# An order of steps behind causal attention: the first pair's choice of experts and the last pair's correlation

## The chip, the cores and the metric

The kernel runs on one NeuronCore of a Trainium2 chip. The metric is the device time of one execution in microseconds (us). Three timed executions of the kernel before took 415.69, 417.39 and 417.79 us, median 417.39; one more was profiled.

## What is computed

A decoder of two layers on `x` of 4 sequences by 256 rows by 128 columns, with a context of the same size. The first layer is a state-space step, a cross attention and a recurrent cell. The second is causal attention, attention by autocorrelation, and a mixture of experts. Each part is normalised and added to `x`. What matters here are the last two, cut from the reference:

```python
corr = irfft(rfft(Q) * conj(rfft(K)))            # Q from x, K and V from the context
top_vals, top_idx = top_k(corr, 5)               # the 5 best delays of each row
w = softmax(top_vals)
out = sum over i of w[i] * V rolled by top_idx[i]
x = x + out @ wo

g = sigmoid(xf @ gate_w.T)                       # 16 experts
topv, topi = top_k(g, 4)
combine = zeros_like(g); combine[topi] = topv / sum(topv)
h = silu(xf @ e_win) * (xf @ e_vin) * combine    # each expert
x = x + silu(xf @ ws_in) * (xf @ vs_in) @ ws_out + sum over experts of h @ e_wout
```

## The kernel before

The four sequences are worked in pairs, 512 rows each: pair 0 (sequences 0 and 1, "the first pair") is ahead of pair 1 ("the last pair") by a whole part. While pair 1 is still in the autocorrelation, pair 0 is already in the experts. One list, `LORDER` (line 408), gives the order of steps; each engine's program walks through the same list and issues its own share of every step, so the list is the order of the work on TensorE, VectorE and ScalarE at once. `LORDER` is `AORDER` (attention, with pair 0's autocorrelation woven in) and behind it `EORDER` (lines 401 to 407), the stretch of this change. A step is `(name, pair, chunk)`.

Steps of pair 1's autocorrelation, in the order in which each needs the one ahead of it:

- `rows5`: VectorE normalises the rows (L1231). `turn5`: TensorE transposes them (L473), ScalarE copies them out (L968).
- `queries`: TensorE projects (L529), ScalarE copies (L968).
- `spectra`: TensorE multiplies by the Fourier matrix (L875, 8 matmuls), VectorE forms the product with the context's spectrum (L1557 to L1563) and signals `prod_ready`.
- `delays`: TensorE turns it back (L884, L885, 8 matmuls), VectorE finds the best delays (L1569 to L1578).
- `weights`: ScalarE takes the exponent (L1175), VectorE forms weights and a rolling matrix (L1582 to L1588) and signals `mbd_ready`.
- `mix`: TensorE (L893) waits for `mbd_ready`; ScalarE copies (L1182). `out5`: TensorE multiplies (L902, 16 matmuls), VectorE adds to `x` (L1239) and takes the statistics (L1222 to L1225), GpSimd the root (L1650, L1651).
- `rows6`, `turn6`, `logits`: the same for the experts' input and the 16 logits (L911), of which ScalarE takes the exponent (L1186).

Steps of pair 0's experts:

- `choose`: VectorE finds the four best of 16 experts for each row and splits their weights into three bfloat16 parts (L1598 to L1616, 20 instructions on small tiles); it signals `comb_ready`.
- `choice`: TensorE waits for `comb_ready` and transposes these weights (L929, 4 matmuls); VectorE copies them to `combT` (L1620).
- `up c`, c = 0 to 8: two projections on TensorE (L917 into ScalarE's PSUM banks, L919 into VectorE's, 2 matmuls each in the trace), SiLU on ScalarE (L1193), product on VectorE (L1625). Chunk 8 is the shared expert.
- `weigh c`, c = 0 to 7: TensorE spreads the turned weights of a chunk over its columns (L923, one matmul), VectorE multiplies the product of `up c` by them (L1631).
- `down`: TensorE's last projection of a sequence (L937), VectorE adds it to `x` (L1239).

What holds the steps apart beside the data: TensorE writes to eight PSUM banks, four that ScalarE empties and four that VectorE empties, each set taken in turn. A bank is written again when the use four places before has been read:

```python
def vec_bank(key):
    n = for_vec.add(key)
    if n >= 4:
        pe.wait_ge(vec_free, n - 3)
    return pbank(for_vec, key)
```

ScalarE's SiLU has two buffers, so it waits until VectorE has read the product of the `up` two before. All waits are for counts that rise in the order of the list.

Of the kernel before, what the change touches and what calls it, by code (L numbers as in the profile page):

```python
# [92 lines left out]
def decoder(nc, io):  # L93
    ctx = ExitStack()
    with ctx:
# [302 lines left out]
            if 12 <= n < 19:  # L398
                AORDER.append((("turn5", "spectra", "weights", "out5", "rows6", "turn6", "logits")[n - 12], 0, 0))

        EORDER = [("rows5", 1, 0), ("up", 0, 8), ("turn5", 1, 0), ("up", 0, 0), ("queries", 1, 0), ("up", 0, 1), ("spectra", 1, 0)]
        EORDER += [("up", 0, 2), ("choose", 0, 0), ("delays", 1, 0), ("up", 0, 3), ("weights", 1, 0), ("up", 0, 4), ("choice", 0, 0), ("mix", 1, 0), ("up", 0, 5)]
        EORDER += [("out5", 1, 0), ("up", 0, 6), ("weigh", 0, 0), ("rows6", 1, 0), ("up", 0, 7)] + [("weigh", 0, c) for c in (1, 2, 3)]
        EORDER += [("turn6", 1, 0)] + [("weigh", 0, c) for c in (4, 5, 6, 7)] + [("logits", 1, 0), ("up", 1, 8), ("choose", 1, 0), ("down", 0, 0)]
        EORDER += [("up", 1, 0), ("down", 0, 1), ("up", 1, 1), ("choice", 1, 0), ("up", 1, 2)]
        EORDER += [step for c in range(3, 8) for step in (("weigh", 1, c - 3), ("up", 1, c))]
        EORDER += [("weigh", 1, c) for c in (5, 6, 7)] + [("down", 1, 2), ("down", 1, 3)]
        LORDER = AORDER + EORDER
# [1320 lines left out]
def program(nc, arrays):  # L1729

    io = {}
    for name, a in arrays.items():
        io[name] = nc.dram_tensor("in_" + name, a.shape, mybir.dt.from_np(a.dtype), kind="ExternalInput").ap()
    for name in ("x", "ctx"):
        io[name] = io[name].rearrange("b (h p) d -> p (b h) d", p=P)
    out = nc.dram_tensor("out_rows", (B, S, D), F32, kind="ExternalOutput").ap()
    io["out"] = out.rearrange("b (h p) d -> p (b h) d", p=P)
    decoder(nc, io)
# [98 lines left out]
```

## Time and profile before

| | us |
|---|---|
| median of three runs (lowest, highest) | 417.39 (415.69, 417.79) |
| the profiled execution, its own time | 416.31 |
| its span from the first to the last instruction | 414.5 |
| TensorE busy (87% of the span) | 360.6 |
| VectorE busy (61%) | 252.3 |
| ScalarE busy (54%) | 223.6 |
| mean granted clock of TensorE, share of 2.4 GHz | 0.955 |

Times inside the profile count from the first instruction. A busy share is a mean over all stages; which engine sets the pace is read stage by stage, from the idle time ahead of an instruction and from what released it.

### The profile page before, as it was taken

How to read it: one execution, taken by the hardware profiler on the slowest of the kernel's cores; microseconds unless marked ns; L12 is line 12 of the kernel's file. 1: busy time of each engine (PE TensorE's matmuls, PEld its weight loads, DVE VectorE, ACT ScalarE, POOL GpSimd, SP SyncE). 2: the span in 40 equal slices, each digit the busy share in tenths (PEclk: the TensorE clock that was granted, in tenths of full speed). 3: DMA queues.
4: the chain of work that ended last, by engine and by line, in shares of the span. 5: the costliest groups of instructions: out<-in, count | busy, mean ns of one | idle time of the engine just before them, and what ended most of it. 6: DMA issues, size and time to landing. Idle time of an engine off the chain costs nothing.

```text
span 414.5 us, 8334 instructions
## 1 busy us (share of the span) xinstructions
PE 360.6 (87%) x3250; PEld 224.5 (54%) x3250; DVE 252.3 (61%) x659; ACT 223.6 (54%) x441; POOL 85.6 (21%) x127
## 2 busy tenths in 40 slices
PE   2849769879899999899989798899978888699997
PEld 1436346546567556656647644355545655347637
DVE  4958694876685634543534477656884555876361
ACT  2376446995748685676534634398765333422120
POOL 4300444024622623080102111110200020010000
PEclk9968988999999999999999998899999889988999
DMA  7400000000004000000004000000000000000000
GB/s 250 190 1 2 0 1 2 0 2 3 0 2 153 8 0 2 2 0 2 3 2 172 0 2 1 2 3 2 3 3 3 2 0 0 2 1 3 24 0 25
DMA packets 4949, 8.99 MB, mean 22 GB/s; under 512 B 432, under 2 KB 3632, under 8 KB 4656
## 3 DMA queue, kind: packets, MB, share of 16 engines
q1 hardware_dynamic: 4912, 8.48, 6.0%
q8 instruction: 26, 0.43, 0.4%
q14 instruction: 11, 0.09, 0.1%
HBM read 7.95 MB, written 0.52 MB: 20 GB/s over the span
## 4 chain that ended last, share of the span: by engine, by line
PE 63%; DVE 17%; ACT 13%; issue 3%; DMA 2%; SPq 0%; POOL 0%; DVEq 0%; ACTq 0%
PE ps L520 6%; PE ps L650 5%; PE ps L937 4%; PE ps L917 4%; PE ps L662 4%; PE ps L495 4%; PE ps L919 4%; PE ps L730 2%; DMA cx<-in_ctx 2%; PE ps L673 2%; PE ps L834 2%; DVE regA L1325 2%; ACT regB L1095 2%; PE ps L510 2%; PE ps L483 2%
## 5 line engine op out<-in xcount | busy, mean ns | idle before, releaser
L1095 ACT ACTIVATE regA<-ps,shift,rnk 128x256 f32<-128x256 f32 x80 | 38.2, 574 | 8.8 <-PE ps L650 8.8
L1665 POOL TENSOR_TENSOR rnk<-ssq,half 128x8 f32<-128x8 f32 x24 | 40.4, 1685 | 2.0
L1525 DVE TENSOR_REDUCE regA<-ps 128x6 f32<-128x768 f32 (+1 forms) x36 | 30.6, 865 | 13.5 <-PE ps L806 13.5
L1149 ACT ACTIVATE regA<-ps 128x384 f32<-128x384 f32 x64 | 27.4, 494 | 15.2 <-PE ps L810 15.2
L1650 POOL TENSOR_SCALAR rtmp<-mv 128x2 f32<-128x2 f32 x24 | 6.2, 258 | 121.6 <-DVE mv L1225 121.3
L1193 ACT ACTIVATE regA<-ps 128x512 f32<-128x512 f32 x18 | 10.8, 597 | 37.3 <-PE ps L917 37.2
L968 ACT ACTIVATE regA<-ps 128x256 f32<-128x256 f32 (+2 forms) x44 | 20.8, 507 | 12.5 <-PE ps L835 9.4
L1095 ACT ACTIVATE regB<-ps,shift,rnk 128x256 f32<-128x256 f32 x48 | 23.3, 577 | 2.9 <-PE ps L650 2.8
L1625 DVE TENSOR_TENSOR regA<-regA,ps 128x512 f32<-128x512 f32 x18 | 12.4, 686 | 17.0 <-PE ps L919 17.0
L473 PE MATMUL ps<-w_k,urow 128*128 128x128 f32 x40 | 8.9, 327 | 14.0 <-DMA w_k<-in_k 7.4
L917 PE MATMUL ps<-uT,regB 128*128 128x512 f32 x36 | 20.4, 650 | 0.0
L919 PE MATMUL ps<-uT,regB 128*128 128x512 f32 x36 | 20.4, 650 | 0.0
L1412 DVE RECIPROCAL regA<-ps 128x256 f32<-128x256 f32 x8 | 14.1, 1757 | 9.4 <-PE ps L662 9.4
L1276 DVE TENSOR_TENSOR regA<-ps,regA 128x256 f32<-128x256 f32 x16 | 6.8, 422 | 20.3 <-PE ps L520 16.2
L650 PE MATMUL ps<-regA 64*128 64x256 f32 x128 | 17.2, 386 | 1.9 <-ACT regB L994 1.3
L937 PEld LDWEIGHTS ps<-regB,regA 128*128 128x128 f32 x144 | 17.5, 201 | 2.0 <-issue 1.5
L650 PE MATMUL ps<-regA,regB 64*128 64x256 f32 x128 | 18.1, 402 | 0.0
L1651 POOL TENSOR_TENSOR rstd<-rtmp,half 128x2 f32<-128x2 f32 x24 | 17.4, 725 | 2.0
L968 ACT ACTIVATE regB<-ps 128x512 f32<-128x512 f32 (+1 forms) x25 | 11.8, 498 | 11.0 <-PE ps L546 4.8
L495 PE MATMUL ps<-w_x,uT 128*128 128x512 f32 x32 | 17.1, 666 | 0.6 <-DVE uT L1404 0.6
L937 PE MATMUL ps<-regB,regA 128*128 128x128 f32 x144 | 17.6, 284 | 0.0
L1239 DVE TENSOR_TENSOR x<-x,ps 128x256 f32<-128x256 f32 x16 | 6.6, 412 | 17.8 <-PE ps L937 9.8
(292 smaller groups left out, 889.2 us busy)
## 6 DMA issues: line engine op xcount, KB each, us to landing
regB<-in_e SPq DMA_DIRECT2D x1, 1736.0 KB, 6.7
w_x<-in_xw SPq DMA_DIRECT2D x1, 1219.0 KB, 10.5
w_l<-in_l SPq DMA_DIRECT2D x1, 773.0 KB, 10.9
regA<-in_h SPq DMA_DIRECT2D x1, 544.0 KB, 5.0
w_m<-in_m SPq DMA_DIRECT2D x1, 530.0 KB, 6.5
w_f<-in_f SPq DMA_DIRECT2D x1, 514.5 KB, 9.8
x<-in_x SPq DMA_DIRECT2D x2, 256.0 KB, 3.1
cx<-in_ctx SPq DMA_DIRECT2D x1, 512.0 KB, 8.0
```

Source lines behind the costliest of these rows:

```text
L495: pe.matmul(t, (uT[0] if s else cnT)[:, tile // 2, tile % 2 * P:(tile % 2 + 1) * P], w, start=True, stop=True)\
L520: last = pe.matmul(t[32 * g:32 * g + 32, :], of[:, at:at + 32], pT[4 * c + g][:, kt, :], start=(kt == 0), stop=(kt == 3))
L650: last = pe.matmul(banks[r][:, kt % 2 * 256:(kt % 2 + 1) * 256], keys[rows, :], qT[rows, c, at:at + S], start=True, stop=True)
L917: pe.matmul(t, w1, uT[0][:, 2 * p:2 * p + 2, :], start=True, stop=True).then_inc(act_full, 1)
L919: pe.matmul(t, w3, uT[0][:, 2 * p:2 * p + 2, :], start=True, stop=True).then_inc(vec_full, 1)
L937: last = pe.matmul(t[:, hf * P:(hf + 1) * P], hid[:, k, at:at + P], G["w_out"][:, k * P:(k + 1) * P], start=(k == 8), stop=(k == 7))
L968: act.activation(dst, src, ACT.Copy, scale=scale).then_inc(act_free, 1)
L1095: last = act.activation(pT[n % XH][:, 2 * v + kt, :], scores[:, kt, :], ACT.Exp, bias=shift[:, 1:2], scale=rnk[:, v, 2 * b + kt, n % XH:n ...
L1149: act.activation(pT1[:, (b - LAG) % 3, key[2], :], pbank(for_act, ("col", *key), 3 * P), ACT.Exp, scale=1.0 / 11.3125)\
L1525: last = vec.tensor_reduce(mx[:, b % 2, i, heads, :], scores[:, :, 0:3 * P].rearrange("p g (m k) -> p g m k", m=3), AX.X, ALU.max)
L1651: pool.tensor_tensor(dst, tmp, half[:, 0:n], ALU.pow).then_inc(done, 1)
L1665: pool.tensor_tensor(rnk[:, s, tile, :], ssq[:, s, tile, :], half[:, 0:XH], ALU.pow).then_inc(rnk_ready, 1)
```

## The change

Three steps of pair 0 are written at other places of `EORDER`. `choose` goes from behind `up 2` to directly behind `rows5` of pair 1. `choice` goes from behind `up 4` to behind `up 1`, in front of `spectra`. `weigh 0` goes from behind `up 6` to behind `up 4`, in front of `mix`. `rows5`, `up 8` and so on keep their order among themselves. The first of the three lines of the table, before and now:

```diff
-        EORDER = [("rows5", 1, 0), ("up", 0, 8), ("turn5", 1, 0), ("up", 0, 0), ("queries", 1, 0), ("up", 0, 1), ("spectra", 1, 0)]
...
+        EORDER = [("rows5", 1, 0), ("choose", 0, 0), ("up", 0, 8), ("turn5", 1, 0), ("up", 0, 0), ("queries", 1, 0), ("up", 0, 1), ("choice", 0, 0)]
...
```

ScalarE, GpSimd and the queue of DMAs have no instruction in these steps, and their order is the same as before. In the pieces below `-` is a row that stood there before, `+` one that stands there now.

On VectorE, at the end of the last pair's `rows5` (L1231): `choose` begins with L1598 and L1600; L1625 is the product of an `up`, L1557 to L1563 the last pair's spectra.

```order
 L1231 TENSOR_SCALAR urow<-x,mv,rstd 128x128 x4
-L1625 TENSOR_TENSOR regA<-regA,ps 128x512 x3
-L1557 TENSOR_TENSOR cnT<-ps,regB 128x256
-L1558 SCALAR_TENSOR_TENSOR cnT<-ps,w_l,regB 128x256
-L1559 TENSOR_TENSOR w_m<-cnT 128x256
-L1560 SCALAR_TENSOR_TENSOR cnT<-ps,w_l,regB 128x256
-L1561 TENSOR_TENSOR cnT<-ps,regB 128x256
-L1563 TENSOR_TENSOR w_m<-cnT 128x256
-L1625 TENSOR_TENSOR regA<-regA,ps 128x512
 L1598 TENSOR_SCALAR regA<-regA 128x64
 L1600 RECIPROCAL regA<-regA 128x4x16
```

Three products, the spectra and a fourth product now come behind the 20 instructions of `choose`, of which the last two rows are the first.

On TensorE, behind `up 1` (L917, L919): L929 are the transposes of `choice`, L875 is the last pair's `spectra`.

```order
 L917 MATMUL ps<-uT,regB 128x512
 L919 MATMUL ps<-uT,regB 128x512
+L929 MATMUL ps<-regA 48x128 x4
 L875 MATMUL ps<-cx,w_l 128x256 x4
 L917 MATMUL ps<-uT,regB 128x512
```

The transposes now stand in front of the spectra, on an engine that takes its work in order.

On TensorE, behind `up 4`: L893 is the last pair's `mix`, L923 the matmul of `weigh 0`.

```order
 L917 MATMUL ps<-uT,regB 128x512
 L919 MATMUL ps<-uT,regB 128x512
-L929 MATMUL ps<-regA 48x128 x4
+L923 MATMUL ps<-regA 128x512
 L893 MATMUL ps<-w_l,w_f 128x128 x2
 L917 MATMUL ps<-uT,regB 128x512
```

In front of the mix the weighing now stands where the transposes stood. Behind `up 6`, further down, the row of L923 is gone.

## Rows read from the trace of the kernel before

**Rows 1.** The page, part 4: the chain that ended last, shares of the span by engine.

```profile
PE 63%; DVE 17%; ACT 13%; issue 3%; DMA 2%; SPq 0%; POOL 0%; DVEq 0%; ACTq 0%
```

**Rows 2.** Table by windows: length, busy time of each engine (instructions), granted clock, DMA.

```profile
327.40:330.80 3.40, 3.40 (x26) 3.11 (x19) 1.21 (x6) 1.35 (x4) 0.37 (x2) 0.51 0.02 5
341.90:348.50 6.60, 6.60 (x29) 4.36 (x28) 2.03 (x4) 2.73 (x6) 0.00 (x0) 1.00 0.00 0
351.30:357.00 5.70, 5.70 (x20) 3.14 (x20) 5.26 (x30) 1.88 (x2) 0.00 (x0) 1.00 0.00 0
357.00:360.40 3.40, 0.01 (x1) 0.00 (x0) 3.13 (x15) 2.09 (x3) 0.00 (x0) 1.00 0.00 0
360.40:366.30 5.90, 5.84 (x25) 4.06 (x26) 2.38 (x7) 1.27 (x3) 0.00 (x0) 0.71 0.02 4
...
374.30:381.80 7.50, 7.50 (x42) 5.99 (x42) 5.18 (x27) 2.10 (x3) 0.00 (x0) 0.77 0.00 0
```

**Rows 3.** Timeline, VectorE: start, length, instruction, [idle before it and its releaser].

```profile
341.88 0.68 DVE L1625 TENSOR_TENSOR regA<-regA,ps 128x512 f32<-128x512 f32 x1
...
348.55 0.42 DVE L1557 TENSOR_TENSOR cnT<-ps,regB 128x256 f32<-128x256 f32 x1 [1.04 <-PE ps L875]
```

**Rows 4.** Timeline, VectorE: first pair's choice, last pair's delays and weights.

```profile
351.65 0.19 DVE L1598 TENSOR_SCALAR regA<-regA 128x64 f32<-128x64 f32 x1
...
355.61 0.42 DVE L1569 MAX8 w_f<-ps 128x8 f32<-128x256 f32 x1
...
358.24 0.69 DVE L1625 TENSOR_TENSOR regA<-regA,ps 128x512 f32<-128x512 f32 x1
...
359.91 0.49 DVE L1588 TENSOR_TENSOR w_f<-w_f,w_l 128x128 f32<-128x128 f32 x2
```

**Rows 5.** Timeline, TensorE: both mixes, spectra, delays, transposes of the turned weights.

```profile
326.50 0.71 PE L893 MATMUL ps<-w_l,w_f 128*128 128x128 f32 x4 [1.91 <-DVE w_f L1588]
...
346.62 1.89 PE L875 MATMUL ps<-cx,w_l 128*128 128x256 f32 x8
...
351.28 0.67 PE L884 MATMUL ps<-w_l,w_m 128*128 128x256 f32 x2 [1.05 <-DVE w_m L1563]
...
356.61 0.40 PE L929 MATMUL ps<-regA 128*48 128x128 bf16 x4
360.46 0.71 PE L893 MATMUL ps<-w_l,w_f 128*128 128x128 f32 x4 [3.45 <-DVE w_f L1588]
```

**Rows 6.** Timeline, TensorE and VectorE: the first pair's delays.

```profile
320.23 0.67 PE L884 MATMUL ps<-w_l,w_m 128*128 128x256 f32 x2 [1.09 <-DVE w_m L1563]
...
322.24 0.43 DVE L1569 MAX8 w_f<-ps 128x8 f32<-128x256 f32 x1 [1.77 <-PE ps L885]
```

**Rows 7.** Chain that ended last: start, length, engine and line.

```profile
364.07 2.29 PE ps L902 x16
366.36 0.86 PE ps L917 x2
...
368.07 0.32 PE ps L923
368.39 1.06 PE ps L917 x2
...
389.29 0.33 PE ps L929 x4
...
403.48 8.32 PE ps L937 x72
```

**Rows 8.** Timeline, ScalarE: table loads, the exponent (L1175) and a SiLU (L1193).

```profile
354.76 1.28 ACT L1175 ACT_TABLE_LOAD   x1
357.67 0.21 ACT L1175 ACTIVATE w_f<-w_f 128x10 f32<-128x10 f32 x1 [1.64 <-DVE w_f L1573]
357.90 1.28 ACT L1193 ACT_TABLE_LOAD   x1
359.20 0.60 ACT L1193 ACTIVATE regA<-ps 128x512 f32<-128x512 f32 x1
```

More of the change, by code:

```diff
@@ L399, in decoder @@
                 AORDER.append((("turn5", "spectra", "weights", "out5", "rows6", "turn6", "logits")[n - 12], 0, 0))
-        EORDER = [("rows5", 1, 0), ("up", 0, 8), ("turn5", 1, 0), ("up", 0, 0), ("queries", 1, 0), ("up", 0, 1), ("spectra", 1, 0)]
-        EORDER += [("up", 0, 2), ("choose", 0, 0), ("delays", 1, 0), ("up", 0, 3), ("weights", 1, 0), ("up", 0, 4), ("choice", 0, 0), ("mix", 1, 0), ("up", 0, 5)]
-        EORDER += [("out5", 1, 0), ("up", 0, 6), ("weigh", 0, 0), ("rows6", 1, 0), ("up", 0, 7)] + [("weigh", 0, c) for c in (1, 2, 3)]
+        EORDER = [("rows5", 1, 0), ("choose", 0, 0), ("up", 0, 8), ("turn5", 1, 0), ("up", 0, 0), ("queries", 1, 0), ("up", 0, 1), ("choice", 0, 0)]
+        EORDER += [("spectra", 1, 0), ("up", 0, 2), ("delays", 1, 0), ("up", 0, 3), ("weights", 1, 0), ("up", 0, 4), ("weigh", 0, 0), ("mix", 1, 0), ("up", 0, 5)]
+        EORDER += [("out5", 1, 0), ("up", 0, 6), ("rows6", 1, 0), ("up", 0, 7)] + [("weigh", 0, c) for c in (1, 2, 3)]
         EORDER += [("turn6", 1, 0)] + [("weigh", 0, c) for c in (4, 5, 6, 7)] + [("logits", 1, 0), ("up", 1, 8), ("choose", 1, 0), ("down", 0, 0)]
```

## The prediction

> **What bounds the kernel now.** Read the shares of the chain that ended last first: TensorE holds 63% of it and VectorE 17% [rows 1], so a TensorE kernel with stretches in which VectorE sets the pace. Then read the stretch between the last attention row and the last pair's delays in a table by windows: from 341.9 to 348.5 us TensorE is busy all the time and VectorE only 2.03 of 6.60 us; from 357.0 to 360.4 it is the other way round, VectorE 3.13 of 3.40 us and TensorE nothing; and from 360.4 to 366.3 TensorE is busy again, at a mean granted clock of 0.71 [rows 2]. The reader is to see that VectorE has room early, and that it is the bound just after. The timeline says with what: the first pair's `choose` (start 351.65, next step 355.61: 3.96 us) stands between the last pair's spectra and its `delays`, and `delays`, one product and `weights` follow [rows 4]. TensorE's mix waits for them, idle 3.45 us until 360.46 [rows 5].
>
> **The change, part by part.** Nothing is added or removed; three steps of the first pair move forward in the list that all engines follow. ScalarE, GpSimd and the DMA queue get the same order as before; only VectorE and TensorE change.
>
> *1. `choose` goes ahead of `up 8`.* Its inputs were ready long before (the logits belong to the attention stage). It starts where the first product started, 341.88 [rows 3], a little later by the tail of `rows5`, and takes 3.96 us [rows 4]: done by 345.9. Behind it on VectorE stand three products (0.69 us each at most, by the one at 358.24 [rows 4]: 2.07) and the copy of the turned weights, which I take below 0.7, the price of a product on more rows. That makes 348.7 at the latest. The spectra's sums reach VectorE at 348.55 plus the shift of step 2, 348.95. So `choose` is hidden, with some 0.3 us to spare. Two others wait for the late product: ScalarE's third SiLU (its buffer) and the spectra's PSUM bank, which the first product frees at 346.6; TensorE asks for that bank at 346.95. If this cover were gone, each microsecond of lateness would delay the spectra by one.
>
> *2. The four transposes of `choice` go ahead of the spectra.* Before, they ran at 356.61, in front of TensorE's idle time, so they were free [rows 5]. Now they stand on TensorE's path at 346.62, where it is busy without a gap. `comb_ready` comes at 345.9, so they don't wait. The nearest row is the other pair's, 0.33 us in the chain; the projection behind such a short bf16 step takes 1.06 instead of 0.86 us [rows 7], 0.20 more. Cost 0.33 to 0.53; I take 0.40, since the spectra's first matmul is half as wide.
>
> *3. From the spectra to the mix.* From VectorE's first spectra instruction to TensorE's delays it is 348.55 to 351.28 = 2.73 us [rows 3, 5]. TensorE's delays take 2.01 us until VectorE sees them, by the other pair, where nothing is in between [rows 6]. From `delays` on VectorE to the mix on TensorE it is 355.61 to 360.46 = 4.85 us, the product in between included [rows 4, 5]. Sum 9.59; before it was 348.55 to 360.46 = 11.91. So 3.96 us of `choose` leave, and 1.6 us of a new wait of VectorE for the delays take their place: that is late next. Gain 2.32 − 0.40 = **1.92 us**; ends 1.8 and 2.0. The mix starts at 358.54.
>
> *4. TensorE's idle time and its clock.* TensorE ends the fourth `up` of this stretch and `weigh 0` (0.32 us [rows 7]) near 357.3, so it idles some 1.2 us in front of the mix instead of 3.45. The granted clock after the 3.45 us is 0.71 in the mean: 2.4 GHz and 1.2 GHz mixed [rows 2]. After the 1.91 us in front of the first pair's mix it fell too (0.51 over the next 3.4 us), and after the 1.05 us in front of the delays it stayed at 1.00 [rows 2, 5]. 1.2 us is nearest to the last, so I take the upper level. Then the mix costs 0.71 (as its row), the `up` 2 × 0.86, and the 16 matmuls of `out5` 16 × 8.32/72 = 1.85 us [rows 5, 7]: 4.28 in place of 360.46 to 366.36 = 5.90 [rows 7]. Gain **1.62 us**; ends 0 (it falls as before) and 1.62.
>
> *5. `weigh 0` goes from behind `up 6` into the idle time.* Behind `up 6` it cost 0.32 us and made the next projection 0.20 longer [rows 7]: **0.52 us**. VectorE also multiplies it earlier, outside the stretch between the residuals and `rows6`. Lower end 0: the normalisation (VectorE, GpSimd, `rows6`) becomes the bound there.
>
> The sum is 1.92 + 1.62 + 0.52 = **4.06 us**, ends 1.8 and 4.2. What follows (seven weighings, logits, second pair) keeps its order and its length. The trace is of an execution of 416.31 us; that is 1.08 below the median of the three runs, and the middle of the four executions is 416.85. 416.85 − 4.06 = **412.8 us** (on the profiled execution alone 412.2).
>
> *A rule that speaks against it.* The exponent of `weights` needs a table load, which starts at 354.76, 3.48 us behind the delays' first matmul, and takes 1.28; behind the next load (357.90 to 359.18) the SiLU starts at 359.20, with nothing between [rows 8]. In the change the load starts at 351.67 + 3.48 = 355.15 and the exponent (0.21) is done by 356.7; VectorE asks for it behind `delays` (358.24 less 355.61 = 2.63) and a product (0.69), 353.68 + 3.32 = 357.0: hidden by 0.3 us. The Trainium skill ("ScalarE: Activation LUTs", What ACT_TABLE_LOAD costs) gives 1283 ns for the load and another 1380 ns of drain for each switch of a set. By that the exponent would be late by 1.1 us and the sum would be 3.0; the row agrees with its first figure, and 0.02 us stands where its second should.
>
> **The rivals.**
> *The clock falls anyway.* For it: it also fell between 374.3 and 381.8 (0.77 [rows 2]) without a long pause, after short weighings. Against it: the 1.05 us pause. Term 4 is gone: 416.85 − 2.44 = 414.4.
> *The exponent becomes the wait.* ScalarE has 0.3 us of slack; were a load worth twice its 1.28 us here, the mix would be 1.0 us late: 413.8. Against it: the 0.02 us behind the load [rows 8]. The page of the Trainium skill named above is the rule for it.
> *The later low stretch moves.* A clock of 0.77 over 7.5 us is 3.4 us at the lower level, a loss of 1.7. With everything earlier it may vanish (411.1) or be doubled (414.5).
> *Nothing comes of it:* another wait that I don't see sets the mix, within the noise of 416.85.
> *Slower: the turned weights stop TensorE.* TensorE takes its work in order; at 346.62 it now waits for `comb_ready`, with the spectra behind it, which the whole chain needs. The slack is 0.7 us. If `choose` took twice its 3.96 us beside TensorE's and ScalarE's traffic, the products behind it would free the spectra's bank at 350.6, 3.6 us late, and TensorE's idle time would come here, with its 1.62 of low clock: 412.8 + 3.6 + 1.6 = 418.0. It decides from 2.5 us of lateness on (4.06 less 1.6). Against it: `choose` has run beside a busy TensorE before, in 3.96 us.
>
> **How the numbers follow.** Forecast 0.62, clock falls 0.16, exponent 0.06, low stretch gone 0.05, doubled 0.04, nothing 0.04, slower rival 0.03. The range takes in the first five, 411.0 (from the 411.1) to 415.2 (the 414.5, with a third of the spread of the runs, 2.1 us, on top): the forecast's own is 411.8 to 413.8. A measurement can tell about 0.5%, 2.1 us, from no change, that is 415.3 against the median of 417.39. Faster by more: 0.62 + 0.11 of the clock case + 0.05 of the exponent + 0.05 + 0.02 = 0.85; within: what is left of these and the empty case, 0.12; slower by more: 0.03, kept for the last rival at its worse end.
>
> **What would show it.** In the changed kernel's timeline `choose` (L1598 to L1616) starts near 342 and lasts 4 us; L929 stands at 346.6 with no idle time; L1557 starts near 348.95; VectorE waits some 1.6 us for L885; the first mix matmul of the last pair starts near 358.5 with about 1.2 us idle in front, and the window behind it has a clock of 1.00. L923 stands alone ahead of the mix. Wrong would be: L929 waiting for VectorE, the exponent of L1175 releasing VectorE, or a clock near 0.7 behind the mix.

## The result and the profile after

Six executions of the changed kernel took 407.56 to 414.70 us, median 412.35; six of the kernel before, 415.69 to 417.79, median 417.15. The ratio is 0.985 with a 95% interval of 0.9801 to 0.99: faster by 1.5%. The executions of the changed kernel scatter by 1.8%, and the comparison leaves out those over 1.5% above a kernel's fastest, which were 414.43 and 414.70 here and none of before. The forecast was 412.8, with a range from 411.0. The median lies 0.45 under the forecast; the time by the ratio, 0.985 × 417.15 = 410.9, lies 0.1 under the range. The mean of all six, 411.66, lies inside it. The profiled execution took 412.23 us.

The page of the changed kernel, its first lines and part 4 (for part 4 see [rows 1]):

```profile
span 410.4 us, 8334 instructions
...
PE 358.0 (87%) x3250; PEld 222.3 (54%) x3250; DVE 252.5 (62%) x659; ACT 223.8 (55%) x441; POOL 85.7 (21%) x127
...
PE 61%; DVE 18%; ACT 14%; issue 4%; DMA 2%; POOL 1%; SPq 0%; DVEq 0%; ACTq 0%
```

The same instructions stand in it, and TensorE's share of the chain is two points lower. This execution's earlier part is 1.5 us later than in the one of [rows 2] (the first pair's addition of the autocorrelation, L1239, is at 340.51 instead of 339.00), with no edit in front of it (over the first 70 us the granted clock was 0.85, in the other execution 0.88); the stretches below are therefore compared by their lengths. VectorE's timeline of the changed kernel, around the moved choice of experts:

```profile
343.39 0.19 DVE L1598 TENSOR_SCALAR regA<-regA 128x64 f32<-128x64 f32 x1
...
347.24 0.20 DVE L1616 CAST regA<-regA 128x64 bf16<-128x64 f32 x1
347.35 1.28 DVE L1625 TENSOR_TENSOR regA<-regA,ps 128x512 f32<-128x512 f32 x2
...
349.43 0.41 DVE L1620 COPY regA<-ps 48x512 bf16<-48x512 bf16 x1
...
350.59 0.42 DVE L1557 TENSOR_TENSOR cnT<-ps,regB 128x256 f32<-128x256 f32 x1 [0.75 <-PE ps L875]
...
355.33 0.43 DVE L1569 MAX8 w_f<-ps 128x8 f32<-128x256 f32 x1 [1.55 <-PE ps L885]
...
357.97 0.69 DVE L1625 TENSOR_TENSOR regA<-regA,ps 128x512 f32<-128x512 f32 x1
358.58 0.15 DVE L1582 TENSOR_REDUCE w_x<-w_f 128x2 f32<-128x10 f32 x1
```

From L1598 to L1625 it is 3.96 us, as in [rows 4], and VectorE is then early for the spectra: it waits 0.75 us for TensorE ahead of L1557. The wait that the choice of experts used to fill is now seen as 1.55 us in front of L1569. TensorE's timeline of the changed kernel:

```profile
348.23 0.40 PE L929 MATMUL ps<-regA 128*48 128x128 bf16 x4
348.56 1.99 PE L875 MATMUL ps<-cx,w_l 128*128 128x256 f32 x8
...
353.33 0.67 PE L884 MATMUL ps<-w_l,w_m 128*128 128x256 f32 x2 [1.05 <-DVE w_m L1563]
...
358.66 0.39 PE L923 MATMUL ps<-regA 48*128 48x512 bf16 x1
360.20 0.71 PE L893 MATMUL ps<-w_l,w_f 128*128 128x128 f32 x4 [1.15 <-DVE w_f L1588]
...
362.46 1.95 PE L902 MATMUL ps<-regB,w_x 128*128 128x128 f32 x16
```

The transposes stand without idle time in front, and the pause ahead of the mix (L893) is 1.15 us where it was 3.45 [rows 5]. The table by windows of the changed kernel, for the stretches of [rows 2]: behind the first pair's mix, the moved choice, delays and weights, the pause, the last pair's mix and `out5`, and 7 us from the last pair's logits on:

```profile
328.90:332.30 3.40, 3.40 (x27) 3.08 (x20) 1.20 (x6) 1.32 (x4) 0.29 (x2) 0.54 0.02 5
343.40:350.00 6.60, 6.47 (x29) 4.02 (x30) 5.87 (x29) 2.73 (x6) 0.00 (x0) 1.00 0.00 0
353.30:358.60 5.30, 5.27 (x16) 2.95 (x16) 3.54 (x13) 2.37 (x4) 0.00 (x0) 1.00 0.00 0
359.10:360.20 1.10, 0.00 (x1) 0.01 (x1) 0.97 (x4) 1.09 (x2) 0.00 (x0) 1.00 0.00 0
360.20:364.20 4.00, 4.00 (x24) 3.04 (x25) 2.58 (x5) 1.30 (x4) 0.00 (x0) 1.00 0.03 6
370.80:377.80 7.00, 7.00 (x50) 5.97 (x50) 5.36 (x25) 2.27 (x4) 0.00 (x0) 1.00 0.00 0
```

In the stretch where VectorE had 2.03 of 6.60 us to do it now has 5.87. The clock behind the shorter pause is 1.00, where it was 0.71; behind the first pair's mix, which the change doesn't touch, it falls as before. And the last row holds what was not forecast: the clock is 1.00 at the logits too, where 374.3 to 381.8 had 0.77 [rows 2].

### The profile page after: what moved, and what is told of

The parts are those of the page before. It is cut to its first block, busy times and chain, and to the rows that moved or that the text cites. A ratio compares the mean times of both kernels' runs of the same rounds, so it can differ in the third digit from the quotient of the medians.

```text
span 410.4 us, 8334 instructions
## 1 busy us (share of the span) xinstructions
PE 358.0 (87%) x3250; PEld 222.3 (54%) x3250; DVE 252.5 (62%) x659; ACT 223.8 (55%) x441; POOL 85.7 (21%) x127
## 4 chain that ended last, share of the span: by engine, by line
PE 61%; DVE 18%; ACT 14%; issue 4%; DMA 2%; POOL 1%; SPq 0%; DVEq 0%; ACTq 0%
PE ps L520 6%; PE ps L650 5%; PE ps L937 4%; PE ps L662 4%; PE ps L917 3%; PE ps L495 3%; PE ps L919 3%; PE ps L730 2%; DMA cx<-in_ctx 2%; PE ps L673 2%; PE ps L834 2%; DVE regA L1325 2%; ACT regB L1095 2%; PE ps L510 2%; PE ps L483 2%
## 5 line engine op out<-in xcount | busy, mean ns | idle before, releaser
L1193 ACT ACTIVATE regA<-ps 128x512 f32<-128x512 f32 x18 | 10.8, 598 | 33.9 <-PE ps L917 32.8
L917 PE MATMUL ps<-uT,regB 128*128 128x512 f32 x36 | 20.0, 638 | 0.0
L473 PE MATMUL ps<-w_k,urow 128*128 128x128 f32 x40 | 8.9, 327 | 12.5 <-DMA w_k<-in_k 7.4
L1625 DVE TENSOR_TENSOR regA<-regA,ps 128x512 f32<-128x512 f32 x18 | 12.3, 687 | 10.8 <-PE ps L919 8.9
L495 PE MATMUL ps<-w_x,uT 128*128 128x512 f32 x32 | 18.1, 700 | 0.6 <-DVE uT L1404 0.6
L919 PE MATMUL ps<-uT,regB 128*128 128x512 f32 x36 | 18.5, 596 | 0.0
L937 PEld LDWEIGHTS ps<-regB,regA 128*128 128x128 f32 x144 | 16.5, 192 | 1.5 <-issue 1.0
L1239 DVE TENSOR_TENSOR x<-x,ps 128x256 f32<-128x256 f32 x16 | 6.6, 413 | 17.1 <-PE ps L937 9.5
L520 PE MATMUL ps<-regA,regB 128*32 128x256 f32 x160 | 16.8, 382 | 0.0
## 6 DMA issues: line engine op xcount, KB each, us to landing
w_x<-in_xw SPq DMA_DIRECT2D x1, 1219.0 KB, 10.6
```

Source lines behind the costliest of these rows:

```text
L495: pe.matmul(t, (uT[0] if s else cnT)[:, tile // 2, tile % 2 * P:(tile % 2 + 1) * P], w, start=True, stop=True)\
L520: last = pe.matmul(t[32 * g:32 * g + 32, :], of[:, at:at + 32], pT[4 * c + g][:, kt, :], start=(kt == 0), stop=(kt == 3))
L917: pe.matmul(t, w1, uT[0][:, 2 * p:2 * p + 2, :], start=True, stop=True).then_inc(act_full, 1)
L919: pe.matmul(t, w3, uT[0][:, 2 * p:2 * p + 2, :], start=True, stop=True).then_inc(vec_full, 1)
L937: last = pe.matmul(t[:, hf * P:(hf + 1) * P], hid[:, k, at:at + P], G["w_out"][:, k * P:(k + 1) * P], start=(k == 8), stop=(k == 7))
```

## The experiments

Theory A: the shorter path (1.9 + 0.5 us) and the clock kept behind the last pair's mix (1.6) are the whole gain. Theory B: the clock changes elsewhere as well, and gives or takes a part. Each experiment has its own profile and its times. Beside the times stands the **time at the lower level**: the mean granted clock g lies between 1.2 and 2.4 GHz (0.5 and 1), so TensorE spent span × 2 × (1 − g) at 1.2 GHz. Over 61 executions of the kernel before, timed beside these experiments, that is 39.8 us in the mean, at a mean time of 417.45 (411.37 to 420.16). The means below, and their differences, are over all executions of a kernel; "either way" is a 95% interval from the scatter of both sets.

**The change again, twice.** No edit.

> The changed kernel itself, for the spread of its runs and one more profile. Theory (the low-clock stretch at the weighings and logits, 374 to 378 us before, comes and goes with the execution): times lie on steps of about 1.7 to 2.3 us between 407.5 and 415, and a profile with the stretch is as much longer. Rival (the change has removed that stretch for good): every profile shows 1.00 from the mix to the end, and the spread comes from low stretches in the first 70 us alone.

> The changed kernel once more, for its spread and a third profile. So far the mean over its runs is 412.25 us at 33.9 us of low clock (span times twice the missing share of the granted clock), before 417.4 at 39.9. Theory (the change spares one low stretch, behind the mix; the one at the weighings comes and goes): more runs bring the low clock to about 36.5 us and the mean to 413; the profile's clock is 1.00 from the mix to the weighings, whatever it is at the weighings. Rival (the change spares two): the mean stays under 412.3 and low clock under 34.

Measured: ratios 0.9851 (0.9798 to 0.9904) and 0.9882 (0.9818 to 0.9946). With the first six that makes 18 executions: mean 412.13 (407.56 to 416.47), 33.7 us at the lower level. The change is worth 5.3 us in the mean (1.3 either way). Mean and low time lie just under the 412.3 and 34 that the rival of the second expectation asked for, the change sparing two stretches; with this scatter that decides nothing, and both new profiles show the stretch at the logits (clock 0.76 over the 7 us from there), so the change has not removed it for good.

**Four more profiles**, two of the kernel before and two of the changed one, for where the clock is low.

> The kernel before, for one more profile. Theory (the pause of 3.45 us lowers the clock in every execution, the weighings in some): the clock from the mix to up 6 is under 0.8 again, that at the weighings and logits 1.00 or about 0.75. Rival (both come and go): 1.00 behind the mix in at least one of three profiles.

> As for the first look at the kernel before: under 0.8 behind the mix by the theory, and 1.00 there in at least one of three profiles by the rival.

> The changed kernel, for a fourth profile. Theory (the late low stretch comes and goes, the one behind the mix is gone): 1.00 from the mix to up 6, and at the weighings 1.00 or about 0.75. Rival: under 0.8 behind the mix in at least one.

> The changed kernel, for a fifth profile: as for the fourth, 1.00 from the mix to up 6 by the theory, and 1.00 or about 0.75 at the weighings and logits.

They took 414.54 and 419.28 (before), 409.67 and 416.02 (changed). Table by windows of the first of them, the kernel before (its second is alike, with a clock of 0.75 and 0.76): from the mix on, and 7 us from the logits on.

```profile
358.90:364.60 5.70, 5.66 (x25) 4.13 (x26) 2.47 (x6) 1.27 (x3) 0.00 (x0) 0.74 0.02 4
371.50:378.50 7.00, 7.00 (x37) 5.21 (x37) 4.21 (x17) 2.22 (x4) 0.00 (x0) 0.76 0.00 0
```

The same two stretches in the first new profile of the changed kernel:

```profile
357.70:361.70 4.00, 4.00 (x24) 3.04 (x25) 2.62 (x6) 1.28 (x3) 0.00 (x0) 1.00 0.01 2
368.30:375.30 7.00, 7.00 (x50) 5.95 (x50) 5.35 (x25) 2.23 (x4) 0.00 (x0) 1.00 0.00 0
```

And in the second:

```profile
362.30:366.30 4.00, 3.99 (x24) 3.03 (x25) 2.57 (x5) 1.32 (x4) 0.00 (x0) 1.00 0.03 6
372.90:379.90 7.00, 7.00 (x36) 5.09 (x36) 4.20 (x16) 2.28 (x4) 0.00 (x0) 0.76 0.00 0
```

Behind the mix the clock fell in 3 of 3 profiles of the kernel before and in 0 of 5 of the changed one. At the logits it fell in 3 of 3 and in 3 of 5. Over all 18 profiles of this case, those of the experiments below included: where the clock fell behind this mix it fell at the logits too (4 of 4); where it did not, it fell there in 6 of 14. One program, two executions, 6.35 us apart: 26.9 us at the lower level in the one and 44.7 in the other. Which stretches are low differs between executions, in the first 70 us and between 250 and 345 as well.

**Only `choose` moved.** `choice` and `weigh 0` stand where they stood before. Against the changed kernel, in part:

```diff
-... ("queries", 1, 0), ("up", 0, 1), ("choice", 0, 0)]
+... ("queries", 1, 0), ("up", 0, 1), ("spectra", 1, 0)]
...
-... ("weigh", 0, 0), ("mix", 1, 0), ("up", 0, 5)]
+... ("choice", 0, 0), ("mix", 1, 0), ("up", 0, 5)]
-... ("up", 0, 6), ("rows6", 1, 0), ("up", 0, 7)] ...
+... ("up", 0, 6), ("weigh", 0, 0), ("rows6", 1, 0), ("up", 0, 7)] ...
```

> The kernel before with choose alone moved behind the last pair's rows; choice and the first weighing stay where they were. Theory (VectorE's 3.96 us leave the path to the mix, the shorter pause keeps the clock): choice stays in TensorE's pause and costs nothing, so from the spectra's first VectorE instruction (L1557) to the mix (L893) 9.6 us instead of 11.91, pause ahead of the mix near 1.1 us, clock behind it 1.00: 2.3 + 1.6 = 3.9 us under before. Rival (the time comes from the place of the transposes or of the weighing): under 1 us. Rival (the gain is low-clock stretches that fall otherwise elsewhere): the mix comes no earlier against L1557 and the total scatters about before.

Mean 413.56 over 6 (408.46 to 416.36), ratio 0.9837 (0.9776 to 0.9897), 37.1 us at the lower level: 3.9 us under the kernel before, as expected, with 2.6 either way. TensorE's timeline of this kernel:

```profile
348.74 1.89 PE L875 MATMUL ps<-cx,w_l 128*128 128x256 f32 x8
...
358.73 0.40 PE L929 MATMUL ps<-regA 128*48 128x128 bf16 x4
...
360.26 0.71 PE L893 MATMUL ps<-w_l,w_f 128*128 128x128 f32 x4 [1.13 <-DVE w_f L1588]
```

The pause is short with this part alone, and the clock over the 4 us from the mix on is 1.00. From the spectra on TensorE to L1557 (350.67) it is 1.93 us here; from the transposes to L1557 in the changed kernel 350.59 − 348.23 = 2.36: the turned weights cost 0.43.

**`choose` and `choice` moved**, `weigh 0` behind `up 6` as before. Against the changed kernel, in part:

```diff
-... ("weigh", 0, 0), ("mix", 1, 0), ("up", 0, 5)]
+... ("mix", 1, 0), ("up", 0, 5)]
-... ("up", 0, 6), ("rows6", 1, 0), ("up", 0, 7)] ...
+... ("up", 0, 6), ("weigh", 0, 0), ("rows6", 1, 0), ("up", 0, 7)] ...
```

> The change without its last part: choose and choice are moved, the first weighing stays behind up 6. Theory: the transposes cost 0.4 us ahead of the spectra, so L1557 to L893 is again 9.6 us, pause about 1.5 us in front of the mix, and the gain against before is 1.9 + 1.6 = 3.5 us, 0.5 short of the whole change in the stretch from the mix to the first product behind the rows (up 7). Rival (the weighing carries the gain): under 2 us. If the pause of 1.5 us is already enough for the clock to fall, 1.9 us.

Mean 414.06 over 10 (409.76 to 417.81), ratio 0.9914 (0.987 to 0.9958): 3.4 us under the kernel before, where 3.5 was expected, with 1.7 either way. The pause ahead of the mix is 1.46 us, and the clock over the 4 us behind it is 1.00. From the mix (359.80) to the product of `up 7` (L1625 at 368.00) it is 8.20 us; in the changed kernel 360.20 to 367.88, 7.68. So `weigh 0` gives its 0.52 there. The means of these two kernels can't tell 0.5 us: against the changed kernel the first has 1.4 more, with 2.8 either way, the second 1.9 with 2.1.

**The clock alone, first try.** The kernel before with six needless projections in its pause; only the clock should change.

```diff
-                    pe.wait_ge(mbd_ready, p + 1)
                     t = act_bank(("mix", p))
+                    if p == 1:
+                        for _ in range(6):
+                            pe.matmul(t, G["ws_in"], uT[0][:, 0:2, :], start=True, stop=True)
+                    pe.wait_ge(mbd_ready, p + 1)
```

> The kernel before, its order unchanged, with six needless projections (128x512, two matmuls each) on TensorE in the pause ahead of the last pair's mix, into the bank that the mix overwrites. Theory: the pause shrinks from 3.45 to under 1 us, the mix still starts at the same place, the clock behind it stays at 1.00, and the stretch from the mix to up 6 takes 4.3 instead of 5.9 us: 1.6 us under before. Rival (all of the change's gain is the clock): 4 us or more. Rival (the clock behind the mix doesn't hang on the pause): 0.71 as before and no gain.

Mean 416.63 over 12, ratio 0.9976 (0.9942 to 1.001): 0.8 us under the kernel before, with 1.3 either way, where 1.6 was expected. TensorE's timeline of this kernel, where L893 are now the needless matmuls and L896 is the mix:

```profile
358.52 5.42 PE L893 MATMUL ps<-uT,regB 128*128 128x512 f32 x12
363.78 0.61 PE L896 MATMUL ps<-w_l,w_f 128*128 128x128 f32 x4
...
367.72 1.02 PE L920 MATMUL ps<-uT,regB 128*128 128x512 f32 x2
```

Each projection is two records of 0.43 us, so six took 5.42 us, more than the pause: the mix came 1.7 us late. The clock was held (1.00 over the 4 us from the mix on; mix to `up 6` 3.94 us), at the price of the path.

**The clock alone, second try**: three of them.

```diff
-                        for _ in range(6):
+                        for _ in range(3):
```

> The kernel before with three needless projections in the pause ahead of the last pair's mix (the six before overran it, 5.4 us against a pause of 3.45). Theory: they take 2.6 us, the mix starts as late as before behind the delays (9.2 us from L884), the clock behind it is 1.00, the stretch from the mix to up 6 takes 3.9 to 4.1 instead of 5.7 us: 1.7 us under before in the mean, more if the filled pause also spares the low stretch at the weighings. Rival (all of the change's gain is the clock): 4 us or more. Rival (the pause is not what lowers the clock there): no gain.

Mean 416.72 over 12, ratio 1.0011 (0.9968 to 1.0054). The mix now comes on time, 9.19 us behind the delays, as in [rows 5], and its clock is 1.00. The table by windows of this kernel, from the mix on and from the weighings to the first `down`:

```profile
359.90:363.90 4.00, 3.94 (x23) 2.98 (x24) 2.17 (x6) 1.27 (x3) 0.00 (x0) 1.00 0.02 6
371.10:379.00 7.90, 7.90 (x30) 5.83 (x30) 4.36 (x19) 2.25 (x4) 0.00 (x0) 0.57 0.00 0
```

In this execution what is kept behind the mix is lost 11 us later, in one long low stretch. The mean is 0.7 us under the kernel before, with 1.2 either way, where 1.7 was expected; the low time is 1.9 us less (3.0 either way) where one spared stretch would be 3.4. So the times allow the expected gain as well as none, and that the later loss is the rule is not shown: the profile with six needless projections has 1.00 at the logits. What the row does show is that the later stretches needn't stand still when the clock of one is changed.

**The slower rival's mechanism**: the first pair's choice of experts done twice, so that the turned weights come 4 us later.

```diff
-                    after(vec.tensor_scalar(gde[:, tiles], gex[:, tiles], 1.0, None, ALU.add))
...
+                    for again in range(2 if p == 0 else 1):
+                        after(vec.tensor_scalar(gde[:, tiles], gex[:, tiles], 1.0, None, ALU.add))
...
```

> The changed kernel with the first pair's choose done twice in a row, the same values computed again, 3.96 us more on VectorE where choose now stands; the signal to TensorE comes behind the second. Theory (slack of some 0.7 us at the transposes): TensorE waits about 3.2 us at L929, L1557 comes 3.3 us later, the pause lowers the clock there: 3.3 + 1.6 = 5 us over the changed kernel, about the time of before or a little over. Rival (the cover is far larger, TensorE has other work): under 1 us over the changed kernel.

Mean 418.97 over 10, ratio 1.007 (1.0032 to 1.0107), 42.2 us at the lower level: 6.8 over the changed kernel's mean (1.5 either way, 5 expected), and slower than before. TensorE's timeline of this kernel:

```profile
353.97 0.62 PE L929 MATMUL ps<-regA 128*48 128x128 bf16 x4 [3.27 <-DVE regA L1617]
354.65 3.75 PE L875 MATMUL ps<-cx,w_l 128*128 128x256 f32 x8
```

TensorE stands 3.27 us in front of the transposes, and the spectra behind them run at the lower level, 3.75 us instead of 1.99. The wait is real; in the changed kernel slack alone keeps it away, 0.79 us of it (L1616 ends at 347.44, L929 starts at 348.23).

**The pause brought back**: the changed kernel with three needless additions on VectorE ahead of the rolling matrix.

```diff
+                    if p == 1:
+                        for _ in range(3):
+                            after(vec.tensor_tensor(sab[:, 0, :], sab[:, 1, :], sab[:, 1, :], ALU.add))
                     for b in pair:
```

> The changed kernel with three needless additions of 128x512 on VectorE ahead of the last pair's rolling matrix, so that the mix is late by about 1.9 us and TensorE's pause ahead of it is 3.0 us instead of 1.15; everything else stays in the change's order. Theory (the shorter pause is what keeps the clock): the clock behind the mix falls as in the kernel before, 1.9 + 1.6 = 3.5 us over the changed kernel. Rival (the clock there stays for another reason, the order of steps or chance): only 1.9 us over.

Mean 417.03 over 10, ratio 1.0035 (0.9994 to 1.0077), 4.9 over the changed kernel's mean (1.4 either way, 3.5 expected), about the time of before. TensorE's timeline and the table by windows from the mix on, this kernel:

```profile
362.09 0.91 PE L893 MATMUL ps<-w_l,w_f 128*128 128x128 f32 x4 [3.33 <-DVE w_f L1591]
```

```profile
362.00:366.00 4.00, 3.91 (x8) 2.06 (x9) 1.23 (x3) 1.27 (x3) 0.00 (x0) 0.57 0.02 4
...
376.00:380.00 4.00, 4.00 (x14) 2.60 (x14) 1.94 (x7) 1.62 (x2) 0.00 (x0) 0.57 0.00 0
```

The pause is 3.33 us, and the clock is low behind it again, with the changed order otherwise kept: it is the pause, and not the order, that goes with the low clock there. The Trainium skill ("TensorE: Matmul & The Clock Gate", HAM oscillation — how this bites in real kernels) tells of a matmul kernel that waits for a DMA ahead of each group of matmuls: the clock goes back to its lower level in each wait, and the next group starts there, every time. The first row agrees, for a wait for VectorE. The second low stretch, at the logits, stands in the kernel before too.

**Needless matmuls in every pause** of the changed kernel: ahead of both mixes and beside the weighings 4 to 7.

```diff
+                    t = act_bank(("mix", p))
+                    if p == 1:
+                        pe.matmul(t[:, 0:256], G["ws_in"], uT[0][:, 0, :], start=True, stop=True)
+                    else:
+                        for _ in range(2):
+                            pe.matmul(t, ident, uT[1][:, 0:2, :], start=True, stop=True)
...
+                    if p == 0 and c >= 4:
...
+                        pe.matmul(pbank(for_act, ("gl", 1))[:, 256:512], G["ws_in"], uT[0][:, 0, :], start=True, stop=True)
```

> The changed kernel with needless matmuls where TensorE is thin: two projections' width (1.7 us) in the pause of 1.9 us ahead of the first pair's mix, half a projection in the pause ahead of the last pair's mix, and a quarter of one ahead of each of the weighings 4 to 7, where TensorE waits for VectorE. Theory (pauses and thin stretches lower the clock, and the late low stretch is the one at the weighings): the low stretches at 328 and 371 us are gone in the profile and the time is 1.6 us under the changed kernel for the first, up to 1.6 for the second, with a smaller spread. Rival (low stretches come by chance of the execution): the same times and spread as the changed kernel, or slower by the added work.

Mean 411.63 over 6, ratio 0.9888 (0.9829 to 0.9948), 27.6 us at the lower level. Low time fell by 6.1 us against the changed kernel, and the mean by 0.5 only (2.2 either way), where 1.6 or more was expected: the profile has no low stretch behind the first pair's mix nor at the logits, but from the mix to the logits it is 12.5 us (360.65 to 373.17) instead of 10.6, with the needless matmuls among the weighings on the path.

**Only the pause ahead of the first pair's mix filled**, the changed kernel otherwise.

```diff
+                    t = act_bank(("mix", p))
+                    if p == 0:
+                        for _ in range(2):
+                            pe.matmul(t, ident, uT[1][:, 0:2, :], start=True, stop=True)
                     pe.wait_ge(mbd_ready, p + 1)
-                    t = act_bank(("mix", p))
```

> The changed kernel with 1.7 us of needless matmuls in TensorE's pause ahead of the first pair's mix. Theory (each low stretch follows a pause or thin work of its own): the low stretch behind that mix, 328 to 333 us in the changed kernel, is gone for good: 3.4 us less of low clock, 1.6 us under the changed kernel, the path as long as before. Rival (a spared stretch comes back at the next thin place, as where the last pair's pause was filled in the kernel before): a low stretch of double length near 338 to 345, and under 0.5 us.

Mean 409.68 over 6 (408.14 to 410.91), ratio 0.9826 (0.9775 to 0.9877), 26.1 us at the lower level: 2.45 under the changed kernel, with 1.6 either way. TensorE's timeline of this kernel (L905 is `out5`, L893 the needless matmuls):

```profile
325.10 1.98 PE L893 MATMUL ps<-uT,w_k 128*128 128x512 f32 x4 [0.25 <-ACT regA L971]
...
328.51 1.95 PE L905 MATMUL ps<-regB,w_x 128*128 128x128 f32 x16
```

The first pair's `out5` takes 1.95 us; the changed kernel has `330.36 2.75 PE L902` in the same place. Over the 18 profiles, the clock fell within 1.2 us of the end of this pause in all 15 that leave it open, at 1.9 to 2.0 us, and in none of the 3 that fill it. That the 2.45 us are this one stretch is not shown: low time fell by 7.6 us (4.7 either way), more than the 3.4 of the stretch.

**The transposes into the pause in front of the delays**, and `weigh 1` beside `weigh 0`: what the rows of the changed kernel suggest.

```diff
-... ("up", 0, 1), ("choice", 0, 0)]
+... ("up", 0, 1)]
-EORDER += [("spectra", 1, 0), ("up", 0, 2), ("delays", 1, 0), ... ("weigh", 0, 0), ("mix", 1, 0), ("up", 0, 5)]
+EORDER += [("spectra", 1, 0), ("up", 0, 2), ("choice", 0, 0), ("delays", 1, 0), ... ("weigh", 0, 0), ("weigh", 0, 1), ("mix", 1, 0), ("up", 0, 5)]
```

> The changed kernel with the transposes of choice behind up 2, in the 1.05 us in which TensorE waits for the spectra, instead of ahead of the spectra, and with the weighings 0 and 1 both in the pause ahead of the mix. Theory (the transposes cost 0.43 us where the change put them, a weighing behind up 7 keeps VectorE 0.61 us longer in the stretch that TensorE waits for there): L875 to L1557 falls from 2.36 to 1.93 us, L1557 to the mix stays at 9.6, from the product of up 7 to the logits 0.4 to 0.6 less: 0.9 us under the changed kernel at the same low clock. Rival (the waits behind up 7 are not VectorE's): only 0.4 us.

Mean 411.58 over 6, ratio 0.9875 (0.9817 to 0.9932). The path is shorter as expected: the 0.43 us of the transposes are gone, and from the product of `up 7` to the logits it is 367.25 to 369.58 = 2.33 us instead of 2.93 (367.88 to 370.81); together 1.03. The mean is 0.55 lower, at 36.1 us of low clock, 2.4 more than in the changed kernel; with some 1.9 us either way this mean settles nothing.

**Both of the last two**, the best version:

> Both together: choice in the pause, two weighings ahead of the mix, and the filled pause ahead of the first pair's mix. Theory: 0.9 + 1.6 = 2.5 us under the changed kernel, near 410 in the mean. Rival (the low stretches come back elsewhere): 0.9 us under it.

Mean 408.82 over 6 (406.92 to 410.21), ratio 0.9813 (0.976 to 0.9865), 27.6 us at the lower level: 3.3 us under the changed kernel (2.5 expected), with 1.7 either way. The table by windows, from 320 us to behind the last low stretch, of this kernel:

```profile
320.00:405.00 85.00, 78.07 (x448) 48.15 (x446) 52.48 (x178) 26.46 (x50) 5.69 (x12) 1.00 0.02 7
```

and of the changed one:

```profile
320.00:410.00 90.00, 80.45 (x457) 50.35 (x456) 54.39 (x184) 27.69 (x53) 5.67 (x12) 0.96 0.02 6
```

The profile of the best version has no low stretch between 320 and 405 us. It is one of the better executions: 20.3 us at the lower level (span 405.6, clock 0.975), where the mean of the six is 27.6.

## Why the prediction was right, and where it was not

Point by point, the changed kernel's rows against the steps:

| step | forecast | measured |
|---|---|---|
| 1, `choose`; VectorE ahead of the spectra | 3.96 us; 0.3 to spare | 3.96; 0.75 (the copy took 0.41, 0.7 was allowed) |
| 2, transposes | 0.40 | 0.43 |
| 3, L1557 to the mix; VectorE's new wait | 9.59; 1.6 | 360.20 − 350.59 = 9.61; 1.55 |
| 4, pause; mix to `up 6` | 1.2; 4.28 | 1.15; 4.21 |
| 5, `weigh 0` | 0.52 | 0.52 |
| the exponent's slack | 0.3 | 0.27 |

So path and clock gave 11.91 − 9.61 − 0.43 = 1.87, 5.90 − 4.21 = 1.69 and 0.52, together 4.08 us on these rows, where the sum said 4.06. The mechanism of the five steps is as forecast. The row on which `up 6` rests is its place on the chain of the changed kernel:

```profile
360.20 0.71 PE ps L893 x4
...
364.41 0.86 PE ps L917 x2
```

The exponent of the weights, ScalarE's timeline of the changed kernel (see [rows 8]):

```profile
356.80 1.28 ACT L1175 ACT_TABLE_LOAD   x1
358.10 0.21 ACT L1175 ACTIVATE w_f<-w_f 128x10 f32<-128x10 f32 x1
358.33 1.28 ACT L1193 ACT_TABLE_LOAD   x1
```

It starts 0.02 us behind its load and ends at 358.31, and VectorE asks for it at 358.58. The Trainium skill ("ScalarE: Activation LUTs", What ACT_TABLE_LOAD costs) would add 1380 ns of drain to the 1283 ns of the load; the load agrees at 1.28 us, the drain does not show, and the measurement decides.

**The step that failed** is the sentence behind the sum, "What follows (seven weighings, logits, second pair) keeps its order and its length". It keeps its order. Its clock does not stand still: at the logits it fell in 3 of 3 profiles before and in 3 of 5 after. The prediction knew the case ("The later low stretch moves", 411.1) and gave it 0.05; two of the five profiles show it. It belonged in the middle of the forecast, and the range should have gone below 411.0. What it is worth can be read off the two chains, from the logits (L911) to a projection behind the low stretch; the kernel before, then the changed one:

```profile
373.35 1.00 PE ps L911 x8
...
387.57 0.86 PE ps L917 x2
```

```profile
370.88 0.99 PE ps L911 x8
...
383.45 0.86 PE ps L917 x2
```

That is 14.22 us against 12.57: 1.65 us in this pair of profiles that no term of the sum has. That the profiled execution, at 412.23, met the 412.2 forecast for it is luck: the 1.65 us are nearly made up by the 1.51 us that its earlier part was longer.

The sizes: over all executions the mean fell from 417.45 (0.6 over the 416.85 that the forecast started from) to 412.13, by 5.3 us. The time at the lower level fell by 6.1 us (39.8 to 33.7), where term 4 would give 3.2, as each microsecond saved is two at half speed. Counted at one half, the clock gave 3.1 us (1.5 either way) and all else 2.2 (0.5 either way); forecast were 1.62 and 2.44. Within each kernel an execution with 1 us more at the lower level is 0.37 us (before) to 0.45 us (changed) longer; by that the clock gave 2.3 to 2.8 and all else 2.5 to 3.0. Either way the path came out near its terms. The clock gave more than the one stretch in the mean, though 1.62 lies at the edge of what the executions leave open. An estimate: two fifths of the 1.65 us at the logits is 0.7, and 4.06 + 0.7 = 4.7 us, within the 1.3 of the 5.3 measured. That the time by the ratio fell just outside the range is in part chance: of the 18 executions of the changed kernel 6 lie under 411.0, 3 over 415.2, and their mean, 412.13, lies inside. But the side is that of the cause left out.

Open: how much of the extra the change causes, and how much is the chance of which executions were measured. That the vanished stretch at the logits comes from the pause ahead of the mix isn't shown: the kernel before with three needless projections had a pause of only 0.69 us and got a longer low stretch there, the one with six had none, and the kernel with only `choose` moved has the stretch and 37.1 us of low time, between the two. Each of these is one profile, and no run sets that stretch alone.

The rivals: the clock falling anyway fell (0 of 5), the exponent fell (0.27 us of slack used by nobody). The slower rival's mechanism works once it is given its condition, but 418.97 for 418.0 is closer than its terms: 418.0 was 5.2 us over 412.8, and measured are 6.8 over 412.13, with 8.5 us more at the lower level where it counted 3.2.

## What to carry to other kernels

Work that one engine does in the shadow of another's busy stretch is free only up to the measured slack; price the new wait, the new instructions on the other engine's path and the shorter pause one by one from rows; here that sum held to 0.1 us. The clock is no such term: the pause that was taken away returned its own stretch in every profile here, but later stretches gained or lost as much again, so put them into the forecast's middle and read the granted clock of several executions. A pause that can't be removed can be filled with needless matmuls, where these end before the wait does, and the total shows whether the gain stays.

## What the runs showed of the hardware that was not expected

- TensorE's clock differs between executions of one program: 26.9 us at 1.2 GHz in one execution of the changed kernel, 44.7 in another, 409.67 and 416.02 us. The Trainium skill ("TensorE: Matmul & The Clock Gate", What's actually happening) says that the clock's monitor runs freely and isn't reset when a kernel starts; the five profiles of one program, with low stretches at different places, are in keeping with that, and no run here tests it.
- The clock stayed at 2.4 GHz behind pauses of 1.05, 1.15 and 1.46 us and was low behind those of 1.91, 3.27, 3.33 and 3.45 us. The length of a pause does not settle it alone: behind one of 1.50 us ahead of the first pair's `turn5` (L473, near 310 us), which every kernel here has, the clock fell within 1.7 us in 7 of the 18 profiles and not in the other 11.
- The clock also fell with no long pause. In the first new profile of the kernel before it fell at 372.1 us, just behind the weighings, and none of TensorE's waits from the mix (358.94) to there was longer than 0.23 us. In the first new profile of the changed kernel it stayed at 1.00 behind weighings with the same waits.
- Needless matmuls of 1.98 us in the pause ahead of the first pair's mix were worth 2.45 us in the mean (1.6 either way); 2.84 us of them ahead of the last pair's mix in the kernel before were worth 0.7 (1.2 either way), and in the one profile of that kernel the clock fell later instead.
